# Causal attention with heads paired in the two halves of the matmul array, inside a one-core vision tower

### Which function is being tuned?

```python
x  = pixel_unshuffle(x)                        # 16 images, 1024 tokens each, 256 channels
h  = layernorm(gelu(x @ w1 + b1) @ w2 + b2) * gamma + beta
xn = layernorm(h)
q, k, v = xn @ Wq.T, xn @ Wk.T, xn @ Wv.T      # 16 heads of 16 columns
s  = where(causal, -inf, q @ k.T / 4)          # 1024 x 1024 for each head and image
h  = h + (softmax(s) @ v) @ Wo.T
h  = h + ffn(layernorm(h))                     # gate/up/down, 704 wide, fake-quantised to int8
```

### What does the change do?

Queries and keys are kept as two fp32r parts instead of three bf16 parts, three slots instead of six (48 rows), padded to 64 rows. Even and odd heads of a group sit in partitions 0 to 63 and 64 to 127, and the products of a pair of heads are issued one after the other, on the two halves of the rows, into different banks. The maxima's rows take three of the padding rows. The diagonal tiles get the causal mask on TensorE, by small bf16 products (`pick` x `mask`) added in PSUM, so that VectorE only reduces; narrow tiles are laid side by side in one bank, which makes 38 reductions a step instead of 48. Value weights are 32 columns a head instead of 17. In the token stage VectorE cuts the projections with one subtraction instead of three operations; the scratch for them holds 512 KB instead of 384 KB for each projection tile, that for the values 1,024 KB instead of 544 KB a chunk. The attention stage begins with transfers of masks and padding rows.

```diff
-VW = DK + 1
+VW = 2 * DK
-SLOTS = 6
+SLOTS = 3
+HALF = 64
@@ tokens: ScalarE, then VectorE
-                    nc.scalar.copy(qkp[:, m, 0, :], ps_p[:, m % 2, :]).then_inc(part1, 1)
+                    nc.scalar.copy(qk2[:, m, 0, :], ps_p[:, m % 2, :]).then_inc(part1, 1)
...
-                rest_of(0)
-                for m in range(4):
-                    dve.wait_ge(rest1, 4 * j + m + 1)
-                    nc.vector.tensor_copy(qkp[:, m, 1, :], rest[:, m, :]).then_inc(part2, 1)
...
-                    nc.vector.tensor_tensor(qkp[:, m, 2, :], rest[:, m, :], qkp[:, m, 1, :],
-                                            ALU.subtract).then_inc(part3, 1)
+                for m in range(4):
                     dve.wait_ge(part1, 4 * j + m + 1)
+                    nc.vector.tensor_tensor(qk2[:, m, 1, :], ps_p[:, m % 2, :], qk2[:, m, 0, :].bitcast(F32),
                                             ALU.subtract).then_inc(rest1, 1)
@@ attention: tiles and slots
-    A_SLOTS = [[by_width[w].pop() for w in ((1, 4, 3, 4, 4) if c0 == 0 else (2, 4, c0 // P))]
-               for _, _, c0 in B_UNITS]
+    FULL = [("full", qb, j) for qb in range(4, 8) for j in range(2)]
+    WIDE = [("diag", qb, j) for qb in (3, 7, 2, 6) for j in range(2)]
+    BOTH = [("diag", 1, None), ("diag", 5, None), ("diag", 0, None)]
+    KINDS = {"f": FULL, "w": WIDE, "b": BOTH}
+    A_SLOTS = [[KINDS[kind].pop() for kind in kinds]
+               for kinds in ("fw", "f", "f", "b", "fw", "fw", "fw", "fw", "fw", "ww", "b", "b")]
-    Q_PART = [0, 0, 0, 1, 1, 2]
-    K_PART = [0, 1, 2, 0, 1, 0]
+    Q_PART = [0, 0, 1]
+    K_PART = [0, 1, 0]
-        qst = [sb(f"q{n}", [P, 2, HG, CH], BF16) for n in range(NB)]
-        kst = [sb(f"k{n}", [P, 2, HG, CH], BF16) for n in range(NB)]
+        qst = [sb(f"q{n}", [P, 2, SEQ], F32R) for n in range(NB)]
+        kst = [sb(f"k{n}", [P, 2, SEQ], F32R) for n in range(NB)]
@@ attention: VectorE
-                    if qb // 4 == kc:
-                        wait_alone(dve, passed, a_ready, ready)
-                        nc.vector.tensor_tensor_reduce(src, src, mask[:, CH - w:], 1.0, NEG,
-                                                       ALU.add, ALU.max, dst).then_inc(a_read, 1)
                     else:
-                        dve.wait_ge(a_ready, ready)
-                        nc.vector.tensor_reduce(dst, src, AX_X, ALU.max).then_inc(a_read, 1)
+                        dst = mx[:, k % 2, 0:8:4, 2 * e:2 * e + 2]
+                        src = bank.rearrange("p (q j n) -> p q j n", q=2, j=2)
+                    nc.vector.tensor_reduce(dst, src, AX_X, ALU.max).then_inc(a_read, 1)
@@ attention: TensorE, the products for the maxima
-                nc.tensor.matmul(ps_a[:, t % NA, 0:w],
-                                 qst[k][0:SR, qb // 4, hh, P * (qb % 4):P * (qb % 4) + P],
-                                 kst[k][0:SR, kc, hh, 0:w], start=True, stop=True).then_inc(a_ready, 1)
+                for x, (q, i, at, kc, w) in enumerate(parts):
+                    for e in range(2):
+                        if x == 0 and not (isinstance(n, int) and n == 0 and t + e < NA):
+                            pe.wait_ge(a_read, len(A_TILES) * n + before(t + e) + 1)
+                        rows = slice(HALF * e, HALF * e + SR)
+                        last[e] = nc.tensor.matmul(banks[e][:, at:at + w],
+                                                   qst[k][rows, i, P * q:P * q + P],
+                                                   kst[k][rows, i, CH * kc:CH * kc + w], start=x == 0, stop=kind == "full",
+                                                   skip_group_check=True)
+                if kind != "full":
+                    copies = CH // wide if j is None else 1
+                    for half in range(2):
+                        for e in range(2):
+                            rows = slice(HALF * e, HALF * e + HALF)
+                            at = wide - P + HALF * half
+                            out = banks[e][:, 0:copies * wide].rearrange("p (s n) -> p s n", s=copies)[:, :, at:at + HALF]
+                            last[e] = nc.tensor.matmul(out, pick[rows, half, :], mask[rows, half, 0:copies, :],
+                                                       start=False, stop=True, skip_group_check=True)
+                for e in range(2):
+                    last[e].then_inc(a_ready, 1)
@@ attention: TensorE, the score products
-                                            kst[k][0:SR + PARTS, kb // 4, hh, P * (kb % 4):P * (kb % 4) + P],
-                                            qst[k][0:SR + PARTS, c, hh, c0:], start=True, stop=True)
+                    rows = slice(HALF * e, HALF * e + HALF)
+                    last = nc.tensor.matmul(ps_s[:, pair_bank(k, pair_at(u, tail) + half), e, at:at + CH - c0],
+                                            kst[k][rows, j, P * kb:P * kb + P],
+                                            qst[k][rows, j, CH * c + c0:CH * c + CH], start=True, stop=True)
```

More of the change, by code:

```diff
@@ L58, in phase_tokens @@
     S["inputs"] = A
+    S["qkr"] = nc.dram_tensor("scratch_qkr", (2, 2, 2, P, TOK), F32).ap()
     with ExitStack() as ctx:
@@ L95, in phase_tokens @@
         nth, ntl = sb("nth", [P, KT, CH], F32R), sb("ntl", [P, KT, CH], F32R)
-        qkp = sb("qkp", [P, 4, PARTS, CH], BF16)
-        rest = sb("rest", [P, 4, CH])
+        qk2 = sb("qk2", [P, 4, 2, CH], F32R)
         vsb = sb("vsb", [P, G, TT, HG, VW])
@@ L131, in phase_tokens @@
         rest1 = sem("rest1")
-        part2 = sem("part2")
-        part3 = sem("part3")
         v_out = sem("v_out")
@@ L156, in store_projections @@
                 for m in range(4):
-                    sp.wait_ge(part3, 4 * j + m + 1)
-                    sp.dma_start(S["qk"][m // 2, j, :, m % 2].rearrange("a p n -> p a n"), qkp[:, m])\
-                        .then_inc(qk_st[m], 16)
+                    sp.wait_ge(rest1, 4 * j + m + 1)
+                    sp.dma_start(S["qkr"][m // 2, :, m % 2, :, bass.ds(CH * j, CH)]
+                                 .rearrange("a p n -> p a n"), qk2[:, m].bitcast(F32)).then_inc(qk_st[m], 16)
                 sp.wait_ge(v_out, 2 * j + 2)
@@ L269, in cut_weight @@
             def cut_weight(n):
-                w, wh, wl = WEIGHTS[n]
+                w, wh, wl = (tensor[:] for tensor in WEIGHTS[n])
+                if n == 2:
+                    w = w.rearrange("p k (x s e) -> p (k x) e s", s=HALF // 2, e=2)
+                    wh, wl = (tensor.rearrange("p k (x e s) -> p (k x) e s", s=HALF // 2, e=2) for tensor in (wh, wl))
                 dve.wait_ge(w_in[n], 16)
-                nc.vector.tensor_copy(wh[:], w[:]).then_inc(w_cut_h, 1)
+                nc.vector.tensor_copy(wh, w).then_inc(w_cut_h, 1)
                 dve.wait_ge(w_cut_h, n + 1)
-                nc.vector.tensor_tensor(wl[:], w[:], wh[:].bitcast(F32), ALU.subtract).then_inc(w_cut, 1)
+                nc.vector.tensor_tensor(wl, w, wh.bitcast(F32), ALU.subtract).then_inc(w_cut, 1)
             def cut_x(i):
@@ L479, in phase_attention @@
         + [(1, kb, P * (kb - 4)) for kb in range(4, 8)]
-    A_WIDTH = {(qb, kc): CH if qb // 4 > kc else P * (qb % 4 + 1) for qb in range(8) for kc in range(qb // 4 + 1)}
-    by_width = {w: [(*tile, hh) for tile, width in A_WIDTH.items() if width == w * P for hh in range(HG)]
-                for w in (1, 2, 3, 4)}
-    A_SLOTS = [[by_width[w].pop() for w in ((1, 4, 3, 4, 4) if c0 == 0 else (2, 4, c0 // P))]
-               for _, _, c0 in B_UNITS]
-    A_TILES = [tile for slot in A_SLOTS for tile in slot]
-    A_FIRST = [sum(len(slot) for slot in A_SLOTS[:u]) for u in range(UNITS)]
+    FULL = [("full", qb, j) for qb in range(4, 8) for j in range(2)]
[4 more added lines that the diff above has]
+               for kinds in ("fw", "f", "f", "b", "fw", "fw", "fw", "fw", "fw", "ww", "b", "b")]
+    A_TILES = [(*slot, e) for slots in A_SLOTS for slot in slots for e in range(2)]
+    A_FIRST = [2 * sum(len(slots) for slots in A_SLOTS[:u]) for u in range(UNITS)]
     TURN_AFTER = 5
@@ L493, in phase_attention @@
     DIAGONAL = [u for u, (c, kb, _) in enumerate(B_UNITS) if kb // 4 == c]
-    Q_PART = [0, 0, 0, 1, 1, 2]
-    K_PART = [0, 1, 2, 0, 1, 0]
+    Q_PART = [0, 0, 1]
+    K_PART = [0, 1, 0]
     NB = 4
-    LOADS = 2 * SLOTS + 1
+    LOADS = 4 * SLOTS + 1
     NP = 4
@@ L516, in phase_attention @@
         osb = sb("osb", [P, 2, CH])
-        mask = sb("mask", [P, CH])
+        pick = sb("pick", [P, 2, P], BF16)
+        mask = sb("mask", [P, 2, 4, HALF], BF16)
+        pad = sb("pad", [HALF - SR, 2 * SEQ])
         ident = sb("ident", [P, P], BF16)
@@ L521, in phase_attention @@
         mrest = sb("mrest", [P, 8, HG])
-        mpart = sb("mpart", [P, 8, PARTS, HG], BF16)
+        mpart = sb("mpart", [P, 8, 2, PARTS, 2], BF16)
         zero = sb("zero", [P, 1])
         credit = sb("credit", [P, 1])
-        mrow = sb("mrow", [PARTS * HG, 2 * CH], BF16)
+        mrow = sb("mrow", [PARTS * HG, 2 * CH])
```

(143 more changed lines are left out.)

22 lines of the change are left out of this document (9 added, 13 removed).

### What does the profiler show before the change?

One profiled execution on the slowest core, in us unless ns is written; L12 is line 12 of the kernel. 1 busy time (PEld: TensorE's weight loads), 2 busy tenths in 40 slices (PEclk: granted clock), 3 DMA queues, 4 the chain that ended last, 5 costly groups with the idle time before them and its releaser, 6 DMA issues. The chain is left out here.

```text
span 3810.5 us, 84541 instructions
## 1 busy us (share of the span) xinstructions
PE 3519.2 (92%) x23080; PEld 1963.3 (52%) x23080; DVE 3247.0 (85%) x8290; ACT 2066.8 (54%) x2694; POOL 1345.2 (35%) x1750
## 2 busy tenths in 40 slices
PE   8999999999958999999999999999999899687998
PEld 7888888888842333333333333333333588232444
DVE  7888888887858889888888888888988598797998
ACT  2332223322213667667666676666766422686876
POOL 3444444444441222222222222222122244564777
PEclk9999999999977999999999999999999999899999
DMA  2222222222245445455455554545543587000333
GB/s 90 100 87 84 96 100 100 100 80 91 96 112 94 80 76 94 83 86 91 78 93 83 87 90 78 91 84 84 93 76 60 174 285 255 6 0 12 110 110 121
DMA packets 202633, 363.12 MB, mean 95 GB/s; under 512 B 22912, under 2 KB 123008, under 8 KB 202240
## 3 DMA queue, kind: packets, MB, share of 16 engines
q1 hardware_dynamic: 202496, 361.79, 41.0%
HBM read 208.08 MB, written 152.04 MB: 95 GB/s over the span
## 5 line engine op out<-in xcount | busy, mean ns | idle before, releaser
L724 ACT ACTIVATE p_prob<-p_ps_s 128x1024 f32<-128x1024 f32 (+2 forms) x1280 | 1145.5, 936 | 543.8 <-PE p_ps_s L868 542.7
L782 DVE CUSTOM_DVE_ANT_0 p_ps_a<-p_ps_a,p_mask 128x128 f32<-128x128 f32 (+3 forms) x2048 | 975.6, 511 | 179.8 <-PE p_ps_a L845 165.4
L845 PE MATMUL p_ps_a<-p_k,p_q 96*128 96x512 bf16 (+3 forms) x3072 | 888.9, 336 | 74.6 <-DVE p_mx L782 44.6
L689 POOL TENSOR_SCALAR_AFFINE_SELECT p_prob<-p_prob 128x512 f32<-128x512 f32 x512 | 324.9, 635 | 1399.5 <-ACT p_prob L724 1399.1
L845 PEld LDWEIGHTS p_ps_a<-p_k,p_q 96*128 96x128 bf16 x3072 | 292.0, 97 | 868.3 <-DVE p_mx L782 600.0
L868 PE MATMUL p_ps_s<-p_q,p_k 99*128 99x512 bf16 (+3 forms) x3072 | 708.4, 328 | 16.3 <-ACT p_mrow L713 5.7
L786 DVE TENSOR_REDUCE p_mx<-p_ps_a 128x1 f32<-128x512 f32 x1024 | 696.1, 686 | 30.1 <-PE p_ps_a L845 25.5
L884 PE MATMUL p_ps_o<-p_prob,p_v 128*17 128x512 f32 (+3 forms) x6144 | 651.1, 493 | 2.6 <-ACT p_osb L733 2.3
L868 PEld LDWEIGHTS p_ps_s<-p_q,p_k 99*128 99x128 bf16 x3072 | 275.4, 98 | 146.9 <-ACT p_mrow L713 20.9
L1331 PE MATMUL p_ps_gu<-yt,wgt 128*128 (+3 forms) x768 | 235.0, 388 | 69.4 <-DVE p_z L1440 31.9
L375 PE MATMUL p_ps_y<-p_w2h,p_gh 128*128 128x256 f32 x1024 | 291.7, 285 | 0.7 <-DVE p_gl L288 0.7
(11 more groups left out here) (171 smaller groups left out, 6011.4 us busy)
## 6 DMA issues: line engine op xcount, KB each, us to landing
scratch_qk<-p_qkp SPq DMA_DIRECT2D x128, 384.0 KB, 2.6
p_q<-scratch_qk SPq DMA_DIRECT2D x384, 128.0 KB, 4.3
p_k<-scratch_qk SPq DMA_DIRECT2D x384, 128.0 KB, 7.2
scratch_h<-p_h SPq DMA_DIRECT2D x64, 512.0 KB, 3.9
scratch_o<-p_osb SPq DMA_DIRECT2D x128, 256.0 KB, 4.7
p_o<-scratch_o SPq DMA_DIRECT2D x32, 1024.0 KB, 7.1
p_h<-scratch_h SPq DMA_DIRECT2D x64, 512.0 KB, 4.5
scratch_v<-p_vsb SPq DMA_DIRECT2D x32, 544.0 KB, 3.6
```

The lines of the kernel that those rows point to most:

```text
L689: nc.gpsimd.affine_select(out=part, in_=part, compare_op=ALU.is_ge, fill=0.0, base=0, pattern=[[0, HG], [1, P]], channel_multiplier=-1).th ...
L724: nc.scalar.activation(prob[u % NP][:, heads[0]:heads[-1] + 1, c0:] .rearrange("p (a b) n -> p a b n", a=2), ps_s[:, pair_bank(k, at), :, ...
L782: nc.vector.tensor_tensor_reduce(src, src, mask[:, CH - w:], 1.0, NEG, ALU.add, ALU.max, dst).then_inc(a_read, 1)
L845: nc.tensor.matmul(ps_a[:, t % NA, 0:w], qst[k][0:SR, qb // 4, hh, P * (qb % 4):P * (qb % 4) + P], kst[k][0:SR, kc, hh, 0:w], start=True, ...
```

### How fast was the old version?

| | before |
|---|---|
| median of 3 runs | 3812.98 us (3808.52 to 3818.34) |
| the profiled execution | 3812.77 us, span 3810.5 us |
| PE (matmul) busy | 3519.2 us, 92% |
| DVE busy | 3247.0 us, 85% |
| ACT busy | 2066.8 us, 54% |
| POOL busy | 1345.2 us, 35% |
| L782 masked maxima on DVE, x2048 | 975.6 us |
| L786 plain maxima on DVE, x1024 | 696.1 us |
| L845 products for the maxima on PE, x3072 | 888.9 us |
| L868 score products on PE, x3072 | 708.4 us |
| L884 value products on PE, x6144 | 651.1 us |

### What did the forecast say?

The prediction took TensorE, closely followed by VectorE, to bound attention, and TensorE the token stage. It summed 3813 - 115 (attention) - 15 (token stage) + 8 (attention's start) = 3691 us, and predicted 3690 us, between 3590 and 3800.

### Faster or slower?

Slower: a run takes 2.4% more time than it did.

| | before | after |
|---|---|---|
| median | 3810.9 us (4 runs) | 3905.3 us (4 runs, 3899.6 to 3907.6) |
| ratio to before | | 1.0241 (95% interval 1.0224 to 1.0257) |
| profiled execution's span | 3810.5 us | 3905.8 us |

A forecast was written before the change was run, and what follows sets the result against it.

The forecast's parts named there:

- Both limits fall, so the step falls: Attention stage: TensorE and VectorE both get less work, so a step of 28.1 us shortens by 1.8 us, 115 us over 64.
- TensorE's saving: Attention stage: with halves running together, weight loads at most 11.3 us and mask products about 2, TensorE saves some 2 us a step.
- no longer forbids that: Attention stage: VectorE's reductions take about 22 us a step instead of 24.4, so VectorE allows the shorter step.
- 0.2 us for waits: Attention stage: three banks for pairs of tiles lose some of the 2 us saving, so 1.8 us a step was taken.
- The rival that was named for a slower kernel: Attention products: halves do not run together, about 4 us a step more at worst, near 3950 us; chance 0.16.
- The mask products: Attention stage: the 44 mask products of a step add about 2 us to TensorE.
- The clock: Attention stage: granted clock of 0.99 before the change; no term for a change of it.
- The token stage: Token stage, bound by TensorE at 1030 of 1110 us: VectorE's lighter cut shortens TensorE's waits by perhaps 15 us.
- The start of attention: Start of the attention stage: masks and padding delay it by about 8 us.

### Why was the prediction wrong?

**The outcome and its cause.** The kernel became 2.4% slower (3905 against 3811 us), where 3690 was forecast. The main cause is the order in which TensorE issues the pairs of tiles for the maxima, with three PSUM banks of which a pair takes two. With that order alone changed, and every instruction kept, the kernel took 3736 us, 169 us less, which is faster than the kernel before. The attention stage was forecast to get 115 us shorter and got 143 us longer (from its first step to its last); with the other order it is 33 us shorter than before. The 82 us that are still missing then are not split further by any run.

**Both limits fall, so the step falls: this step failed.** The prediction took TensorE's saving of 2 us a step, said that VectorE "no longer forbids that", and set aside 0.2 us for waits, where the order of the three banks alone cost 2.3 us a step. Steps at full clock grew from 27.7 to 29.8 us. VectorE's busy share fell from 87% to 75% and TensorE's from 96% to 92%. A tile for the maxima used to claim one bank, and three claim points were spread over a unit; a pair claims two. In a unit with two score pairs one pair of tiles is made behind the values and the next one soon after, ahead of the second score pair; the second tile of that next pair needs the bank of the first tile of the pair before, so VectorE's read of it stands inside TensorE's program. With VectorE's reductions cut to a quarter the step was 26.9 us. The order of the units was in the diff, and the prediction had priced the work but not walked one unit through the banks.

**Where the order loses.** With the four one-pair units reordered alone the kernel took 3800 us, with the two-pair units alone 3798. The step at full clock got 1.21 and 1.41 us shorter, and 2.28 with both. In the one-pair units the tiles stood behind the values, which wait 0.67 us for ScalarE's copy of the output; VectorE idled 2.05 us there.

**TensorE's saving: mis-sized.** The rival that was named for a slower kernel, that the two halves do not run together, did not happen: two matmuls of 512 columns took 0.48 us, and 0.60 before. That the kernel came out near the 3950 us given for that rival is chance; nor does that time follow from its own terms, since 4 us a step are 256 us over 64 steps, which is near 4060. Still, a pair of tiles of 512 columns, priced at 0.24 us, held TensorE 0.34 us (2016.22 to 2016.56) where its weight loads began with it. In the reordered kernel a pair whose loads had begun ahead held it 0.23 us (2015.28 to 2015.51). The two matmuls of a pair start together in both; in the first case each took 0.49 us, in the second 0.39, about what one alone takes (0.40). That the loads make this difference is read from the traces, and no run tested it. An fp32r weight load of 128 columns takes 190 ns where a bf16 one took 97. The Trainium skill, "TensorE: Matmul & The Clock Gate", section "Weight-path perf modes — Fast Weight Load (FWL) and DoubleRow", says that fp32 gets nothing from the fast load; the doubling agrees. Its section "LDWEIGHTS (loading the stationary operand)" says that a load goes by its columns and not its rows; 190 ns at 48 rows here and 188 to 194 at 128 rows in the token stage agree. Its formula, the number of columns divided by 1.2, gives 107 ns for 128 columns, which is near the bf16 load of 97 ns and not the fp32r one of 190. Even with VectorE's work cut to a quarter the step was 26.9 us, when 26.3 was forecast with all of it.

**The mask products.** They were priced at 2 us of TensorE. Without them a step at full clock took 1.36 us less, part of it the shorter way to VectorE's first tile. They are a cost, but less than the order's 2.3 us. The two overlap, since together they exceed the 2.06 us by which the step grew.

**The clock was not in the sum.** It stood at 0.99 in the attention stage before, and the prediction left it there. After the change 20 of 61 steps have a fall to the lower level, 1.2 GHz, each costing about 2 us: 42 us. The fall seen in the timeline starts where TensorE waits in the one-pair units, and with those units reordered only one step, at the start of the stage, had a fall. With the two-pair units reordered instead 8 had one. With the mask products removed, 57 of 61 steps had one in the profiled execution, and the kernel was no faster in three executions of four (3902 us) and 77 us faster in one. The Trainium skill, the same page, section "A second HAM failure mode: psum-queue depth-cycling", describes short idle times between groups of matmuls that make the clock go to and fro; the trace agrees in kind: the clock fell behind a wait of 0.67 us, though it did not behind the same wait a step earlier.

**The token stage: right in kind, mis-sized.** 15 us was forecast and 64 came. TensorE waited about 1.7 us a chunk for the tokens that VectorE's statistics and GpSimd prepare; with VectorE's cut of the projections shortened that wait vanished, and the chunk went from 33.5 to 31.5 us. No run changed the cut alone. The start of attention was to cost 8 us and cost 10.

**Wider values.** They were left out of the sum, rightly: with 17 columns put back the kernel took 3899 us, against 3905.

**What stays open.** With the best order tried a step is 27.5 us at full clock, hardly less than the 27.7 before; from the first step to the last that kernel gains 33 us on the kernel before, half of what the token stage gives (64). Whether bf16 halves with six slots, or a fourth bank, would do better was not tried. Nor is it shown what in a step decides whether the clock falls.

### What carries over to other kernels?

When a change makes an instruction's unit of work larger (a pair instead of one tile), count the buffers that one claim needs, and walk one period through the in-order engine: a claim on a buffer whose reader can start only late in the same period puts that reader into the chain, even though both engines get less work. Falling busy shares on every engine at once in a longer stage are a sign of it; reordering alone is then a cheap test, and here it was worth 4.3% of the kernel. Work taken off a side engine can pay far from where it acts: ask whose wait its chain ended.

### What did the runs show of the hardware that was not expected?

- The granted clock can fall in some steps and not in others of the same program. In the changed kernel it stood at 0.57 over 2 us behind a wait of 0.67 us, and value products took 1.94 us there; behind the same wait one step earlier they took 1.07.
- A kernel with less work on TensorE can show a lower clock: without the mask products the mean granted clock was 0.93 in three executions and 0.95 in one, against 0.96 with them. A step was 28.4 us at full clock, but 30.7 us with the fall that nearly each step of the profiled execution had.
- Two fp32r matmuls of 512 columns on the two halves of the rows start together, and the pair held TensorE 0.34 us where its weight loads began with it and 0.23 us where they had begun ahead.
- Reductions in a row overlap on VectorE: four of 512 columns took 2.48 us, 0.60 apart at a mean duration of 0.684, and those of 384 columns start 0.47 us apart at a duration of 0.553.
